# Four conditional layers on one core: a new order of all engines from batch 6 on, and batch 5's residual and output on other engines

## The chip, the cores and the metric

The kernel runs on one core of a Trainium2 chip. The time is that of one launch on the device in microseconds (us); of several runs the median is given. One further execution was taken by the hardware profiler; all rows come from it. The engines are named as in the profile: PE (TensorE, with PEld for its weight loads), DVE (VectorE), ACT (ScalarE), POOL (GpSimd) and SP (SyncE, which here only issues transfers).

## The reference

A sequence `x` of 8 batches, 256 tokens of 256 values, goes through four layers, each added to its input. Which weights a batch uses comes from four small tables of ids.

```python
def _L0(x, cat_ids, W, b):
    return einsum('bsd,bdh->bsh', x, W[cat_ids]) + b[cat_ids][:, None, :]

def _L1(hidden, W1, b1, v, prompt_type_ids):
    attn_in = tanh(einsum('bsd,da->bsa', hidden, W1) + b1)
    scores = einsum('bsa,a->bs', attn_in, v)
    masked_scores = where(mask, scores[:, None, :], NEG_INF)   # mask: l<=j, l>=j or l!=j, by type
    p = softmax(masked_scores, axis=-1)
    return einsum('bjl,bld->bjd', p, hidden) / mask.sum(-1)[..., None]

def _L2(x, subject_id, weight, bias):
    return einsum('bnh,boh->bno', x, weight[subject_id]) + bias[subject_id][:, None, :]

def _L3(hidden, ids, down_w, down_b, up_w, up_b, ln_g, ln_b):
    z = relu(einsum('bsh,bhk->bsk', hidden, down_w[ids]) + down_b[ids][:, None])
    y = hidden + einsum('bsk,bkh->bsh', z, up_w[ids]) + up_b[ids][:, None]
    mu, var = y.mean(-1), y.var(-1)
    return (y - mu) * rsqrt(var + 1e-5) * ln_g[ids][:, None] + ln_b[ids][:, None]

x = x + _L0(x); x = x + _L1(x); x = x + _L2(x); x = x + _L3(x)
```

## The kernel before

Everything is float32. A batch is worked on as a whole, in tiles of 128 partitions: either feature-major (`x1_fm`, `x3_fm`: 2 blocks of 128 features by 256 tokens) or token-major (`v_tm`, `x3_tm`, `n_tm`: 2 blocks of 128 tokens by 256 features). Batches are numbered 0 to 7, and `LAST` is 7. A name with a number in brackets below, such as x3(5), is the step or tile of that batch.

Each engine has its own program, written out by hand as a list of calls of small functions; an engine takes its instructions strictly in that order, and semaphores hold an instruction until what it reads is there or what it overwrites has been read. The engines work on four batches at once. In turn b of the loop, PE computes layer 0 of batch b+2, the token blocks (values and attention inputs) of b, the pooling and the down projection of b-2, and the up projection of b-3.

The steps of one batch, in the order of its data, with the line of each:

- PE `l0` (L306), DVE `x1` (L460): layer 0. PE `token_block` s = 0, 1 (L317) into `ps_v`.
- DVE `score_bias` (L465), ACT `score_tanh` (L669), DVE `score_sums` (L471), ACT `copy_v` (L673), PE `score_rows` (L328).
- DVE `block_maxima` (L477, L481) and `row_maxima` (L487); ACT `key_exps` (L678), `row_exps` (L684), `other_exps` (L689); PE `key_sum_rows` (L335).
- DVE `row_sums` (L495), `row_sums_inverse` (L500), `row_denominators` (L504), `normalise_weights` (L508), `normalise_probs` (L512); PE `transpose_probs` (L342, L345); ACT `copy_probs` (L694).
- PE `pool` (L356), ACT `own_rows` (L700), DVE `x3` (L519): the input of layer 3, feature-major.
- PE `adapter_down` (L366) into `ps_sd`, DVE `bottleneck_bias` (L525, tile `zbias`), ACT `bottleneck_relu` (L705, tile `z_fm`).
- PE `x3_to_tm` (L377) turns x3 into `ps_y`, where PE `adapter_up` (L403) then adds the up projection. Between the two, x3 itself has to be read out of `ps_y`, for the outer residual. For batches 0 to 4 ACT's `copy_x3` (L709) does that, and POOL's `output_residual` (L830) adds the row `ln_b - up_b`; for 5 and 6 DVE's `residual` (L556) does both in one instruction of 512 columns.
- DVE `y_stats`, `y_mean_var`, `y_var_eps` (L530, L535, L539), POOL `y_rstd` (L834), DVE `y_shift` (L577, tile `nmean`), ACT `y_normalise` (L714, tile `n_tm`), POOL `scale` (L843) and `output_sum` (L854), both in two instructions of 256 columns, then the store by SP.
- Batch 6 is finished by DVE instead: `centre` (L561) and `vector_out` (L571). Batch 7 has the same two steps, per half, with its statistics split in halves (L543, L547, L551) and its residual turned by PE into a bank of its own.

`ps_y` is one bank, and the next batch's `x3_to_tm` waits until `y_normalise` has read it. `x3` (DVE) reads `ps_t` and `ps_p`, which `transpose_probs` and `pool` of the next batch overwrite. `n_tm` and `scaled` have two buffers, `out_tm` three, `x3c` four. What comes after the loop over b = 0 to 6 (layer 0 is over by then) is written out, call by call, for each engine.

Of the kernel before, what the change touches and what calls it, by code (L numbers as in the profile page):

```python
# [7 lines left out]
ALU = mybir.AluOpType  # L8
# [6 lines left out]
P = 128  # L15
# [29 lines left out]

DRAIN = LAST - 2


def build(nc, x_first, xT, w0, w2, w3, rows, ids, out):
    with ExitStack() as ctx:  # L50
# [175 lines left out]
        def _(sp):  # L226
# [58 lines left out]
            for b in range(3, BATCHES):  # L285
                load_gc(b, i3[b])
            for b in range(LAST - 1):
                store(b)
            sp.wait_ge(vector_out_ready, TB)
            sp.dma_start(out[LAST - 1, :, :, :], out_dve[LAST - 1][:, :, :]).then_inc(stored[(LAST - 1) % 3], 16)  # L290
# [7 lines left out]
        def _(pe):  # L298
# [113 lines left out]
            for b in range(LAST):  # L412
                B, C, D = 0 <= b - 1, 0 <= b - 2, 0 <= b - 3
                token_block(b, 0)
                if D:
                    adapter_up(b - 3)
                if C:
                    key_sum_rows(b - 1)
                    pool(b - 2)
                token_block(b, 1)  # L420
                if b == 1:
                    key_sum_rows(0)
                if C:
                    adapter_down(b - 2)
                if b + 2 < BATCHES:
                    l0(b + 2)
                if B:
                    transpose_probs(b - 1)
                if C:
                    x3_to_tm(b - 2)  # L430
                score_rows(b)
            adapter_up(LAST - 3)
            key_sum_rows(LAST - 1)
            pool(LAST - 2)
            token_block(LAST, 0)
# [20 lines left out]
        def _(dve):  # L456
# [107 lines left out]
            def vector_out(b, s):  # L564
# [4 lines left out]
                else:  # L569
# [96 lines left out]
        def _(act):  # L666
# [111 lines left out]
        def _(pool):  # L778
# [66 lines left out]
            def output_sum(b):  # L845
                if b < DRAIN:
                    pool.wait_ge(x3c_ready, all_of(b, TB))
                else:
                    pool.wait_ge(residual_ready, all_of(b - DRAIN))
                if b >= 3:  # L850
# [85 lines left out]
```

## Time and profile before

| | before |
|---|---|
| median of 3 runs | 86.64 us (86.17 to 86.69) |
| time of the profiled execution | 86.26 us |
| its span in the trace | 84.5 us |
| PE busy | 73.6 us, 384 matmuls |
| DVE busy | 57.9 us, 268 instructions |
| ACT busy | 42.4 us, 131 |
| POOL busy | 42.3 us, 94 |
| mean granted clock of PE | 0.982 of full speed |

The span counts from the first to the last record of the trace; 1.8 us of the profiled execution's time lie outside it. Busy time is the sum over an engine's instructions, which can overlap by some hundredths of a microsecond, as an instruction may begin while the one before it writes its last results. A wait is the idle time of an engine just before an instruction, with the instruction that released it. PE computes a float32 matmul in two passes, so the trace shows two rows for one instruction of the program. All times within the run are in us from the span's start.

### The profile page before, as it was taken

Reading aid. Unit: us, or ns where it says so; the run is one execution under the profiler, and the core shown is the slowest. Engines: PE = TensorE matmul, PEld = TensorE weight load, DVE = VectorE, ACT = ScalarE, POOL = GpSimd, SP = SyncE. Lnnn points to the kernel's source line nnn. Section 1 sums busy time; section 2 is a strip of 40 time slices with the busy share of each in tenths; the row PEclk is TensorE's granted clock in tenths of the full one; section 3 lists DMA queues with packets and bytes.
Section 4 is the critical chain, followed back from the end, with each engine's and each line's share of the span. In section 5 each row is a group of like instructions: output and inputs, shape, how many; then the busy total and the mean of one; then the engine's idle time right before and its main releaser. Section 6 shows DMA issues by size and latency. Waiting matters only on the chain.

```text
span 84.5 us, 1614 instructions
## 1 busy us (share of the span) xinstructions
PE 73.6 (87%) x384; PEld 58.8 (70%) x384; DVE 57.9 (69%) x268; ACT 42.4 (50%) x131; POOL 42.3 (50%) x94
## 2 busy tenths in 40 slices
PE   4999999997999999999999999987699956759900
PEld 4998877765869778986889688944587744647600
DVE  0100535869397789679867978793799899379990
ACT  0000064536806772975598378819866894442000
POOL 6420417543100565897398439646965036019820
PEclk9999999999999999999999999999999999999975
DMA  0888899997999999972003000300030000300072
GB/s 0 246 256 209 262 343 406 393 390 209 246 266 246 390 405 398 388 282 89 0 8 124 0 0 0 124 4 0 0 124 0 0 0 8 124 0 0 0 274 98
DMA packets 7098, 13.34 MB, mean 158 GB/s; under 512 B 802, under 2 KB 1058, under 8 KB 7090
## 3 DMA queue, kind: packets, MB, share of 16 engines
q1 hardware_dynamic: 5776, 10.73, 37.6%
q10 hardware_dynamic: 1314, 2.52, 8.9%
q8 instruction: 3, 0.05, 0.3%
q14 instruction: 5, 0.04, 0.1%
HBM read 11.13 MB, written 2.11 MB: 157 GB/s over the span
## 4 chain that ended last, share of the span: by engine, by line
PE 48%; DVE 18%; SPq 12%; DMA 7%; issue 6%; ACT 5%; POOL 1%; DVEq 0%
PE ps_v L317 14%; PE ps_l L306 8%; PE ps_y L403 7%; DMA wt_sb<-w_dram 7%; PE ps_p L356 6%; PE ps_sd L366 6%; SPq L219 4%; DVE x_fm L519 3%; PE ps_y L377 3%; DVE stats L530 3%; SPq L228 3%; ACT n_tm L714 2%; DVE out_dve L571 2%; DVE centred L561 2%; SPq L246 2%
## 5 line engine op out<-in xcount | busy, mean ns | idle before, releaser
L317 PE MATMUL ps_v<-wt_sb,x_fm 128*128 128x320 f32 x64 | 19.5, 435 | 0.3 <-POOL wt_sb L818 0.3
L317 PEld LDWEIGHTS ps_v<-wt_sb,x_fm 128*128 128x128 f32 x64 | 11.2, 190 | 3.7 <-POOL wt_sb L818 0.5
L843 POOL TENSOR_TENSOR scaled<-n_tm,gc_sb 128x256 f32<-128x256 f32 x12 | 8.5, 730 | 7.7 <-ACT n_tm L714 7.7
L306 PE MATMUL ps_l<-x_fm,w_sb 128*128 128x256 f32 x48 | 11.4, 381 | 0.0
L366 PE MATMUL ps_sd<-x_fm,wt_sb 128*128 128x257 f32 x32 | 9.0, 403 | 2.0 <-DVE x_fm L519 2.0
L834 POOL TENSOR_TENSOR rstd<-veps,half_neg 128x2 f32<-128x2 f32 x7 | 4.9, 702 | 11.1 <-DVE veps L539 11.1
L830 POOL TENSOR_TENSOR x3c<-x_tm,gc_sb 128x256 f32<-128x256 f32 x10 | 7.1, 729 | 6.5 <-ACT x_tm L709 6.5
L519 DVE SCALAR_TENSOR_TENSOR x_fm<-ps_t,ps_p,own 128x128 f32<-128x128 f32 x32 | 9.2, 349 | 1.4 <-ACT own L700 1.4
L306 PEld LDWEIGHTS ps_l<-x_fm,w_sb 128*128 128x128 f32 x48 | 9.0, 190 | 1.3
L818 POOL TENSOR_TENSOR wt_sb<-wt_sb,ident 128x256 f32<-128x256 f32 x8 | 5.8, 726 | 7.7 <-DMA wt_sb<-w_dram 7.7
L356 PE MATMUL ps_p<-prob_t,v_tm 128*128 128x129 f32 x64 | 9.0, 284 | 0.0
L854 POOL TENSOR_TENSOR out_tm<-scaled,x3c 128x256 f32<-128x256 f32 x12 | 8.8, 758 | 0.0
L366 PEld LDWEIGHTS ps_sd<-x_fm,wt_sb 128*128 128x128 f32 x32 | 4.9, 188 | 5.5 <-issue 4.1
L403 PE MATMUL ps_y<-wt_sb,z_fm 128*128 128x256 f32 x28 | 7.4, 386 | 1.5 <-ACT x_tm L709 0.8
L700 ACT ACTIVATE own<-ps_p,shift 128x256 f32<-128x256 f32 x16 | 6.8, 471 | 2.4 <-PE ps_p L356 1.9
L356 PEld LDWEIGHTS ps_p<-prob_t,v_tm 128*128 128x128 f32 x64 | 7.9, 192 | 0.1
L669 ACT ACTIVATE ps_v<-pre 128x128 f32<-128x128 f32 x8 | 2.2, 281 | 10.9 <-DVE pre L465 10.8
L530 DVE BATCH_NORM_STATS2 stats<-ps_y 128x6 f32<-128x256 f32 x14 | 5.3, 423 | 3.3 <-PE ps_y L403 3.3
L684 ACT ACTIVATE prob<-nmasked,nmax 128x128 f32<-128x128 f32 x16 | 6.3, 394 | 2.0 <-DVE nmax L487 2.0
L460 DVE SCALAR_TENSOR_TENSOR x_fm<-ps_l,w_sb,x_fm 128x256 f32<-128x256 f32 x12 | 5.3, 480 | 2.9 <-PE ps_l L306 2.9
L403 PEld LDWEIGHTS ps_y<-wt_sb,z_fm 128*128 128x128 f32 x28 | 5.1, 189 | 3.2 <-issue 1.4
L740 ACT ACT_TABLE_LOAD x1 | 1.3, 1283 | 11.3 <-issue 11.3
(86 smaller groups left out, 137.5 us busy)
## 6 DMA issues: line engine op xcount, KB each, us to landing
wt_sb<-w_dram SPq DMA_DIRECT2D x8, 257.5 KB, 6.3
w_sb<-w_dram SPq DMA_DIRECT2D x8, 257.0 KB, 5.3
gc_sb<-table_dram SPq DMA_DIRECT2D x8, 256.0 KB, 6.9
wt_sb<-w_dram SPq DMA_DIRECT2D x5, 321.0 KB, 5.5
out_dram<-out_tm SPq DMA_DIRECT2D x6, 256.0 KB, 2.0
x_fm<-xT_dram ACTq DMA_DIRECT2D x4, 256.0 KB, 5.0
wt_sb<-w_dram ACTq DMA_DIRECT2D x3, 321.0 KB, 5.7
x_fm<-xT_dram SPq DMA_DIRECT2D x3, 256.0 KB, 5.8
```

Source lines behind the costliest of these rows:

```text
L306: mm = nc.tensor.matmul(l0_bank[b][:, m * SEQ:(m + 1) * SEQ], w0_sb[b][:, k * DIM + m * P:k * DIM + (m + 1) * P], x0_fm[b][:, k, :], start ...
L317: mm = nc.tensor.matmul(ps_v[:, s * 512:s * 512 + V_COLS], x1_fm[b][:, k, s * P:(s + 1) * P], wt_sb[b][:, k * V_COLS:(k + 1) * V_COLS], st ...
L356: mm = nc.tensor.matmul(pooled[m][:, j, :], v_tm[b][:, j, m * P:(m + 1) * P], prob_t[b][:, j, 0:P + 1], start=True, stop=True)
L366: mm = nc.tensor.matmul(down, wt_sb[b][:, WD + k * BOT:WD + (k + 1) * BOT], x3_fm[b][:, k, :], start=(k == 0), stop=(k == CH - 1))
L403: nc.tensor.matmul(y_blocks[b][s], z_fm[b][:, s * P:(s + 1) * P], wt_sb[b][:, WU:WU + DIM], start=False, stop=True, skip_group_check=True) ...
L519: nc.vector.scalar_tensor_tensor(x3_fm[b][:, m, j * P:(j + 1) * P], weight_rows[:, j * P:(j + 1) * P], pooled[m][:, 1 - j, P:P + 1], own[b ...
L530: nc.vector.bn_stats(stats[b][:, s, :], y_blocks[b][s]).then_inc(stats_ready, 1)
L684: nc.scalar.activation(prob[b][:, j, :], nmasked[b][:, j, :], ACT.Exp, bias=nmax[b][:, j:j + 1], scale=-1.0, accum_out=psum_row[b][:, j:j ...
L700: nc.scalar.activation(own[b][:, m, :].rearrange("p (j n) -> p j n", j=TB), pooled[m][:, :, 0:P], ACT.Identity, bias=shift[b][:, m:m + 1]) ...
L830: nc.gpsimd.tensor_tensor(x3c[b][:, s, :], x3_tm[b][:, s, :], gc_sb[b][:, DIM:2 * DIM], ALU.add).then_inc(x3c_ready, 1)
L843: nc.gpsimd.tensor_tensor(scaled[b][:, s, :], n_tm[b][:, s, :], gc_sb[b][:, 0:DIM], ALU.mult).then_inc(scaled_ready, 1)
L854: nc.gpsimd.tensor_tensor(out_tm[b][:, s, :], scaled[b][:, s, :], x3c[b][:, s, :], ALU.add).then_inc(out_ready, 1)
```

## The change

From batch 6 on, PE, DVE, ACT and POOL take their steps in another order: turn 6 of the loop is written out too on DVE and ACT, and POOL's and PE's lists are rewritten. `DRAIN`, the first batch whose x3 is read out of `ps_y` by DVE's `residual`, goes from 5 to 6. So batch 5's x3 is copied by ACT and its residual formed by POOL, as for batches 0 to 4. The scaling and the sum of batch 5's output go from POOL to DVE: `vector_scale` and `vector_sum`, each one instruction over 512 columns with both inputs in SBUF.

```diff
-DRAIN = LAST - 2
+DRAIN = LAST - 1
...
-            for b in range(LAST - 1):
+            for b in range(LAST - 2):
                 store(b)
+            sp.wait_ge(vector_sum_ready, 1)
+            sp.dma_start(out[LAST - 2, :, :, :], out_tm[LAST - 2][:, :, :]).then_inc(stored[(LAST - 2) % 3], 16)
...
             def key_sum_rows(b):
                 pe.wait_ge(ekey_ready, all_of(b))
-                if b > 1:
+                if b == LAST - 1:
+                    pe.wait_ge(x3fm_ready, all_of(b - 1, TB * CH))
+                elif b > 1:
                     pe.wait_ge(x3fm_ready, all_of(b - 2, TB * CH))
...
+            def vector_scale(b):
+                dve.wait_ge(gc_in[b], 16)
+                dve.wait_ge(ntm_ready, all_of(b, TB))
+                dve.wait_ge(out_ready, all_of(b - 2, TB))
+                nc.vector.tensor_tensor(scaled[b][:, :, :], n_tm[b][:, :, :],
+                                        gc_sb[b][:, 0:DIM].rearrange("p (o d) -> p o d", o=1).to_broadcast([P, TB, DIM]),
+                                        ALU.mult).then_inc(vector_scaled, 1)
+
+            def vector_sum(b):
+                dve.wait_ge(vector_scaled, 1)
+                dve.wait_ge(x3c_ready, all_of(b, TB))
+                dve.wait_ge(stored[b % 3], 16 * (b // 3))
+                nc.vector.tensor_tensor(out_tm[b][:, :, :], scaled[b][:, :, :], x3c[b][:, :, :], ALU.add).then_inc(vector_sum_ready, 1)
...
-            x3_to_tm(LAST - 1)
+            transpose_probs(LAST)
+            x3_to_tm(LAST - 1)
-            transpose_probs(LAST)
+            pool(LAST)
             adapter_up(LAST - 1)
-            pool(LAST)
...
             y_rstd(LAST - 3)
             scale(LAST - 3)
+            output_residual(LAST - 2)
             y_rstd(LAST - 2)
             output_sum(LAST - 3)
             y_rstd(LAST - 1)
-            scale(LAST - 2)
-            output_sum(LAST - 2)
```

The instructions of ACT in turn 6 of the loop, before, from the pooled rows of batch 4 (`own`) to the exponentials of batch 6 (`ps_v<-pre` is the tanh of batch 6, `n_tm` the normalised tokens of batch 3, `z_fm` and `x_tm` belong to batch 4, `v_tm` to 6, `prob_t<-ps_t` to 5):

```order
L700 ACTIVATE own<-ps_p,shift 128x256 x2
L669 ACTIVATE ps_v<-pre 128x2x64
L714 ACTIVATE n_tm<-ps_y,nmean,rstd 128x256 x2
L705 ACTIVATE z_fm<-ps_sd,zbias 128x256
L673 COPY v_tm<-ps_v 128x512
L694 COPY prob_t<-ps_t 128x2x128
L709 COPY x_tm<-ps_y 128x512
L678 ACTIVATE prob_t<-nscore,nbmax 128x1 x2
```

And the same stretch after:

```order
L741 ACTIVATE own<-ps_p,shift 128x256 x2
L755 ACTIVATE n_tm<-ps_y,nmean,rstd 128x256 x2
L710 ACTIVATE ps_v<-pre 128x2x64
L746 ACTIVATE z_fm<-ps_sd,zbias 128x256
L750 COPY x_tm<-ps_y 128x512
L714 COPY v_tm<-ps_v 128x512
L735 COPY prob_t<-ps_t 128x2x128
L719 ACTIVATE prob_t<-nscore,nbmax 128x1 x2
```

The normalisation has moved ahead of the tanh, and the copy of x3 from last to the place behind `z_fm`.

DVE before, from the statistics of batch 5 (first row) to the output of batch 6; the first `x_fm` row is x3(6), `nmean` is the shift of batch 5, `x3c<-ps_y` the residual of batch 6, the second `x_fm` row x3(7):

```order
L539 TENSOR_SCALAR veps<-meanvar 128x2
L519 SCALAR_TENSOR_TENSOR x_fm<-ps_t,ps_p,own 128x128 x4
L577 SCALAR_TENSOR_TENSOR nmean<-meanvar,rstd 128x2
L495 SCALAR_TENSOR_TENSOR rowsum<-ps_p,wother,psum_row 128x1 x2
L500 RECIPROCAL ps_p<-rowsum 128x2
...
L525 TENSOR_TENSOR zbias<-wt_sb,ps_sd 128x1
L556 TENSOR_TENSOR x3c<-ps_y,gc_sb 128x512
L530 BN_STATS stats<-ps_y 128x6 x2
L535 BN_AGGR meanvar<-stats 128x2 x2
L539 TENSOR_SCALAR veps<-meanvar 128x2
L519 SCALAR_TENSOR_TENSOR x_fm<-ps_t,ps_p,own 128x128 x4
```

And after, where `scaled` and `out_tm` belong to batch 5:

```order
L530 SCALAR_TENSOR_TENSOR x_fm<-ps_t,ps_p,own 128x128 x4
L506 SCALAR_TENSOR_TENSOR rowsum<-ps_p,wother,psum_row 128x1 x2
L511 RECIPROCAL ps_p<-rowsum 128x2
L602 SCALAR_TENSOR_TENSOR nmean<-meanvar,rstd 128x2
...
L536 TENSOR_TENSOR zbias<-wt_sb,ps_sd 128x1
L590 TENSOR_TENSOR scaled<-n_tm,gc_sb 128x512
L567 TENSOR_TENSOR x3c<-ps_y,gc_sb 128x512
L598 TENSOR_TENSOR out_tm<-scaled,x3c 128x512
L530 SCALAR_TENSOR_TENSOR x_fm<-ps_t,ps_p,own 128x128 x4
L541 BN_STATS stats<-ps_y 128x6 x2
```

The shift of batch 5 now stands behind the row sums and their inverse, the two new instructions stand around the residual of batch 6, and x3(7) is ahead of the statistics of batch 6. Elsewhere on DVE, batch 5's `residual` is gone, `bottleneck_bias` of 4 and 5 and the shift of batch 3 come earlier, and `score_bias` of 6 and 7 stands ahead of the row sums of 5 and 6.

## Rows read from the trace of the kernel before

**Rows 1.** The page: busy us by engine (share of the span); engines' shares of the last chain.

```profile
PE 73.6 (87%) x384; PEld 58.8 (70%) x384; DVE 57.9 (69%) x268; ACT 42.4 (50%) x131; POOL 42.3 (50%) x94
...
PE 48%; DVE 18%; SPq 12%; DMA 7%; issue 6%; ACT 5%; POOL 1%; DVEq 0%
```

**Rows 2.** Timeline, first stage: start, length, engine, line, operation; in brackets idle before.

```profile
54.81 1.15 DVE L519 SCALAR_TENSOR_TENSOR x_fm<-ps_t,ps_p,own 128x128 f32<-128x128 f32 x4
...
57.04 0.28 ACT L669 ACTIVATE ps_v<-pre 128x128 f32<-128x128 f32 x1 [1.88 <-DVE pre L465]
57.26 1.00 ACT L714 ACTIVATE n_tm<-ps_y,nmean,rstd 128x256 f32<-128x256 f32 x2
...
57.88 1.41 POOL L843 TENSOR_TENSOR scaled<-n_tm,gc_sb 128x256 f32<-128x256 f32 x2 [1.99 <-ACT n_tm L714]
...
58.31 0.65 PE L377 MATMUL ps_y<-ident,x_fm 128*128 128x128 f32 x4 [0.29 <-ACT n_tm L714]
...
59.24 0.62 ACT L709 COPY x_tm<-ps_y 128x512 f32<-128x512 f32 x1
...
60.00 1.10 PE L403 MATMUL ps_y<-wt_sb,z_fm 128*128 128x256 f32 x4 [0.82 <-ACT x_tm L709]
...
62.22 0.17 DVE L539 TENSOR_SCALAR veps<-meanvar 128x2 f32<-128x2 f32 x1
```

**Rows 3.** Timeline, second stage, to the up projection of batch 5.

```profile
62.05 2.32 PE L317 MATMUL ps_v<-wt_sb,x_fm 128*128 128x320 f32 x8
...
63.51 0.34 DVE L495 SCALAR_TENSOR_TENSOR rowsum<-ps_p,wother,psum_row 128x1 f32<-128x1 f32 x2
...
64.41 0.29 DVE L465 TENSOR_TENSOR pre<-ps_v,first_sb 128x128 f32<-128x128 f32 x1
...
65.08 0.60 PE L377 MATMUL ps_y<-ident,x_fm 128*128 128x128 f32 x4
...
65.57 0.43 PE L328 MATMUL ps_l<-ident,nscore 128*128 128x128 f32 x2
...
65.79 0.69 DVE L556 TENSOR_TENSOR x3c<-ps_y,gc_sb 128x512 f32<-128x512 f32 x1 [0.21 <-PE ps_y L377]
...
66.39 0.41 DVE L477 TENSOR_REDUCE nbmax<-ps_l 128x2 f32<-128x256 f32 x1
...
66.62 1.10 PE L403 MATMUL ps_y<-wt_sb,z_fm 128*128 128x256 f32 x4 [0.19 <-DVE x3c L556]
```

**Rows 4.** Timeline, last stage, to the statistics of batch 7.

```profile
67.76 0.76 DVE L530 BATCH_NORM_STATS2 stats<-ps_y 128x6 f32<-128x256 f32 x2
...
69.00 1.15 DVE L519 SCALAR_TENSOR_TENSOR x_fm<-ps_t,ps_p,own 128x128 f32<-128x128 f32 x4
...
69.74 1.40 POOL L854 TENSOR_TENSOR out_tm<-scaled,x3c 128x256 f32<-128x256 f32 x2
...
70.06 0.42 DVE L577 SCALAR_TENSOR_TENSOR nmean<-meanvar,rstd 128x2 f32<-128x2 f32 x1
...
72.35 0.69 DVE L556 TENSOR_TENSOR x3c<-ps_y,gc_sb 128x512 f32<-128x512 f32 x1 [0.42 <-PE ps_y L377]
...
74.33 0.76 DVE L530 BATCH_NORM_STATS2 stats<-ps_y 128x6 f32<-128x256 f32 x2 [1.28 <-PE ps_y L403]
...
76.54 0.86 DVE L561 SCALAR_TENSOR_TENSOR centred<-ps_y,meanvar,gc_sb 128x256 f32<-128x256 f32 x2
...
77.53 1.36 DVE L571 SCALAR_TENSOR_TENSOR out_dve<-centred,rstd,x3c 128x256 f32<-128x256 f32 x2
...
77.70 1.77 POOL L854 TENSOR_TENSOR out_tm<-scaled,x3c 128x256 f32<-128x256 f32 x2
...
78.87 0.43 DVE L543 BATCH_NORM_STATS2 stats<-ps_v 128x6 f32<-128x256 f32 x1
```

**Rows 5.** Durations of one line's instructions: ns min/median/max, first and last start.

```profile
L577 DVE SCALAR_TENSOR_TENSOR nmean<-meanvar,rstd x6: 149/150/423, 32.5 to 70.1; 128x2 f32<-128x2 f32 x6
...
L571 DVE SCALAR_TENSOR_TENSOR out_dve<-centred,rstd,x3c x2: 489/717/945, 77.5 to 77.9; 128x256 f32<-128x256 f32 x2
```

More of the change, by code:

```diff
@@ L195, in build @@
         vector_out_ready = sem("vector_out_ready")
+        vector_scaled = sem("vector_scaled")
+        vector_sum_ready = sem("vector_sum_ready")
         tanh_ready = sem("tanh_ready")
@@ L426, in _ @@
                     l0(b + 2)
-                if B:
+                if b == LAST - 1:
+                    x3_to_tm(b - 2)
+                    score_rows(b)
                     transpose_probs(b - 1)
-                if C:
-                    x3_to_tm(b - 2)
-                score_rows(b)
+                else:
+                    if B:
+                        transpose_probs(b - 1)
+                    if C:
+                        x3_to_tm(b - 2)
+                    score_rows(b)
             adapter_up(LAST - 3)
-            key_sum_rows(LAST - 1)
             pool(LAST - 2)
@@ L436, in _ @@
             token_block(LAST, 1)
+            key_sum_rows(LAST - 1)
             adapter_down(LAST - 2)
@@ L591, in _ @@
             dve.wait_ge(ident_ps_ready, 1)
-            for b in range(LAST):
+            for b in range(LAST - 1):
                 B, C, D = 0 <= b - 1, 0 <= b - 2, 0 <= b - 3
@@ L619, in _ @@
                     bias_rows()
+            y_stats(LAST - 4)
+            y_mean_var(LAST - 4)
+            y_var_eps(LAST - 4)
+            x3(LAST - 3)
+            y_shift(LAST - 4)
+            score_bias(LAST - 1)
+            row_sums(LAST - 2)
+            row_sums_inverse(LAST - 2)
+            bottleneck_bias(LAST - 3)
+            row_denominators(LAST - 2)
+            normalise_weights(LAST - 2)
+            score_sums(LAST - 1)
+            normalise_probs(LAST - 2)
+            block_maxima(LAST - 1)
+            row_maxima(LAST - 1)
             y_stats(LAST - 3)
@@ L624, in _ @@
             y_shift(LAST - 3)
+            score_bias(LAST)
             row_sums(LAST - 1)
@@ L628, in _ @@
             normalise_weights(LAST - 1)
-            score_bias(LAST)
+            bottleneck_bias(LAST - 2)
+            score_sums(LAST)
             normalise_probs(LAST - 1)
-            score_sums(LAST)
-            bottleneck_bias(LAST - 2)
-            residual(LAST - 2)
             block_maxima(LAST)
@@ L639, in _ @@
             x3(LAST - 1)
-            y_shift(LAST - 2)
             row_sums(LAST)
             row_sums_inverse(LAST)
+            y_shift(LAST - 2)
             row_denominators(LAST)
@@ L646, in _ @@
             bottleneck_bias(LAST - 1)
+            vector_scale(LAST - 2)
             residual(LAST - 1)
+            vector_sum(LAST - 2)
+            x3(LAST)
             y_stats(LAST - 1)
@@ L650, in _ @@
             y_var_eps(LAST - 1)
-            x3(LAST)
+            bottleneck_bias(LAST)
             for s in range(TB):
                 centre(LAST - 1, s)
-            bottleneck_bias(LAST)
             for s in range(TB):
@@ L740, in _ @@
             nc.scalar.activation(table_warm[:, :], ones[:, 0:1], ACT.Exp)
-            for b in range(LAST):
+            for b in range(LAST - 1):
                 B, C, D = 0 <= b - 1, 0 <= b - 2, 0 <= b - 3
@@ L758, in _ @@
                 other_exps(b)
+            own_rows(LAST - 3)
+            y_normalise(LAST - 4)
+            score_tanh(LAST - 1)
+            bottleneck_relu(LAST - 3)
+            copy_x3(LAST - 3)
+            copy_v(LAST - 1)
+            copy_probs(LAST - 2)
+            key_exps(LAST - 1)
+            row_exps(LAST - 1)
             own_rows(LAST - 2)
+            other_exps(LAST - 1)
             y_normalise(LAST - 3)
@@ L762, in _ @@
             bottleneck_relu(LAST - 2)
+            copy_x3(LAST - 2)
             copy_v(LAST)
@@ L845, in output_sum @@
             def output_sum(b):
[L846 to L849, printed above, removed]
+                pool.wait_ge(x3c_ready, all_of(b, TB))
                 if b >= 3:
```

## Prediction, before the changed kernel was run

> **What bounds the kernel now.** I read the page's busy shares first: TensorE (PE) is busy for 73.6 of 84.5 us, and the chain that ended last is 48% PE and 18% VectorE (DVE) [rows 1]. An average of that kind hides where the change sits, so I went on to the timeline from 54 us on, which is what every edit touches. PE has waits there, and three spots mark the stages: the start of the up projection (PE L403) of batch 4 at 60.00 and of batch 5 at 66.62, and DVE's statistics of batch 7 at 78.87 [rows 2 to 4].
>
> In the first stage the tokens of batch 3 hold everything. ScalarE (ACT) does the tanh of batch 6 first, at 57.04, after 1.88 us idle, and only then normalises batch 3 (57.26 to 58.26); PE's turn of x3(4) into ps_y can start only behind that, at 58.31; ACT then copies z, v, probabilities and at last x3 (59.24 to 59.86), and the up projection of batch 4 starts at 60.00 [rows 2]. In the second stage PE runs without a gap until the turn of x3(5) at 65.08; then DVE's residual of batch 5 (65.79 to 66.48) stands ahead of both up projection 5 and the block maxima of batch 7 (66.39) [rows 3]. In the last stage DVE is the engine that carries the end: from the statistics of batch 5 at 67.76 to those of batch 7 at 78.87 (11.11 us) it rests before the residual of batch 6 (0.42) and before statistics 6 (1.28), and a shift of 0.15 and an output pass of 0.48 are stretched to 0.42 and 0.94 while GpSimd (POOL) runs its sums [rows 4, 5]. From 78.87 on nothing is changed, so whatever statistics 7 gain, the end gains.
>
> **The change, first stage.** ACT's new order puts normalise(3) ahead of tanh(6), and copies x3(4) right behind z(4), ahead of v and probabilities. DVE's x3(4) runs from 54.81 to 55.96 as before [rows 2]; the shift of batch 3 now comes straight behind it (issue at 55.87, 0.15 long by [rows 5]), so 56.02. Normalise(3): 56.06 to 57.06 (1.00). Turn of x3(4): 57.12 + 0.65 = 57.77. Copy of x3: 57.81 + 0.62 = 58.43. Up projection 4, which before started 0.14 behind that copy: 58.57 instead of 60.00 [rows 2]. **Gain 1.4.** The side branches are in time: tanh(6) follows at 57.0 and z(4) at about 57.2 to 57.7, before the copy. The transposes of the probabilities of batch 5, put behind the scores of batch 6, end near 58.5; if they were late, their 0.4 us would show. The copies of v(6) and probabilities(5) follow in about 0.9 us, by 59.3, before pool(5) at 59.4. POOL is the tight one: scale(3), sums(3) and residual(4) are six instructions of about 0.7 (two took 1.41 from 57.88 on), 4.15 us in all, and now start near 56.70 and end near 60.85, while the variance of batch 4 is ready at 60.96 (2.39 behind the start of up 4: 60.00, 62.39) [rows 2]; behind that the shift of batch 4 has another 0.5 us to spare.
>
> **Second stage.** PE's work from up 4 to the turn of x3(5) is the same (5.08 us, 60.00 to 65.08 [rows 2, 3]); key_sum_rows(6) only moves inside it, and its reader, row_sums(6), stands behind score_bias(7), which waits for the token blocks anyway. So the turn is at 63.65. On DVE the bottleneck bias of batch 5 now comes ahead of score sums, and the residual of 0.69 is gone from the path to the block maxima of batch 7. Token blocks 7, which ended 4.37 behind the start of up 4 (64.37), end at 62.94. From there DVE has the score bias (0.2), row sums to weights (0.90: 63.51 to 64.41) and zbias(5) (0.1) to 64.2, then the score sums (0.35); the score transposes take 0.43 and their handover 0.1, all with small handovers of 0.04: block maxima at 65.10 instead of 66.39. Up projection 5 waits for ACT's z(5) (0.4, from 64.2) and copy of x3(5) (0.62) instead of the one residual of 0.69: near 65.3, not 66.62. From block maxima to statistics 5 it took 1.37 (66.39 to 67.76), so statistics 5 come at 66.47 instead of 67.76 [rows 3, 4]; up 5 ends just ahead (65.3 + 1.1). **Gain 1.3.** So 0.1 is given back here.
>
> **Last stage, counted on DVE from 66.47.** Statistics to x3(6) take 1.24 and x3(6) 1.06 (67.76, 69.00, 70.06): 68.77. Row sums and inverse now stand ahead of the shift, about 0.44 (0.34 [rows 3] and 0.1 to hand on): shift(5) asks at 69.21. POOL's sums(4) start 0.74 behind the start of x3(6) (69.00, 69.74), so at 68.45, and run two of 0.70 to 69.85; the border between them lies at 69.15 [rows 4]. Before, the shift came during the first sum and ended at 70.48, just behind the end of that sum. Now it comes when the second has just begun. I take it that it waits that one out: 69.92, a gain of only 0.56 here. Normalise(5): 69.96 to 70.98. Vector_scale(5) needs both halves of it: 71.02. It and vector_sum(5) are the new operations: 512 columns, both inputs in SBUF. The trace has no such row. Its nearest is the residual, 512 columns from PSUM and SBUF, 0.69 long, with the next instruction 0.60 behind it (65.79, 66.39) [rows 3]. From above it is bounded by the output pass of 256 columns with x3c, two SBUF inputs, 0.49, so twice 0.98 [rows 5]; from below 0.60, since no DVE row has fewer ns a column. I take 0.60 each, nearest in shape, and because at 256 columns an input in PSUM makes hardly a difference (centring, two in 0.86 [rows 4], against 0.49 for one with both in SBUF). So residual(6) could start at 71.62 but waits for the turn of x3(6) (71.08 to 71.73): 71.84; vector_sum 72.44; x3(7) 73.04 instead of near 75.5 (1.16 behind statistics 6). Its inputs (0.9 from the shift to the last normalised probabilities, 0.8 for the transposes and their copy, 0.6 for the first half of pool(7), 0.5 for ACT's own rows, all rough) come near 72.8, just ahead, since transposes 7 and pool(7) are ahead of the turn of x3(6) and of up 6 now. Statistics 6 then follow x3(7) with no wait (1.06: 74.10); up 6 is over by 73.9. Then 1.24 to the end of veps, 0.08 for zbias(7), 0.78 for centring (0.86 with its tail [rows 4]): 76.20; output 6 twice 0.40 (77.5, 77.9 [rows 5]), now alone: 77.00 for statistics 7 (up 7, behind z(7) at 75.9, gives its first half by 76.6). **Against 78.87: gain 1.9.** The 1.70 us of idle in front of residual 6 and statistics 6 has been filled with 1.2 us of new passes, and the 0.46 that output 6 lost to POOL is gone, since POOL's scale(5) and sums(5) (77.70 to 79.47) are gone too [rows 4].
>
> The store of batch 5 waits on another semaphore and is issued near 73, not behind the sums that end at 79.47; the last stores are issued as before behind the last output, so no term. 86.26 - 1.87 = 84.4 us, against the profiled execution's own 86.26; its median of three is 86.64, and that much more would make 84.8 of it. I stay with 84.4, since the one wait I charge in full (shift 5) can only be cheaper.
>
> The Trainium skill ("SBUF — State Buffer", section "Who interferes with whom") says that a VectorE instruction with two SBUF inputs and a GpSimd instruction that reads SBUF exclude each other for the whole instruction, whichever started first. By that rule shift(5) pays 0.6 us as charged, and the two new passes stay free of it only while GpSimd rests, as here from 69.9 to the variance of batch 6 at 75.3. Were the port shared instead, shift 5 would lose 0.1 or 0.2 and the sum would be near 83.9; the stretched rows (0.42, 0.94) agree with the rule.
>
> **Rivals.**
> *Shift 5 slips between POOL's two sums* (or lies ahead of both). It misses the border by 0.06 us, which is less than I can count. Then it ends at about 69.35, everything behind it is up to 0.5 earlier: 83.9. Chance 0.25.
> *The first-stage gain stays out.* Should another input hold up 4, such as POOL's residual(4) making rstd(4) over 0.6 late, or ACT's order giving it back at the copy of v, 1.3 of the 1.87 is lost: 85.7. For it speaks that POOL has 0.1 to spare; against it, that each of ACT's inputs has its row. Chance 0.08.
> *The two passes are dear.* DVE has hardly 0.5 us of rest left behind 66.5, so each ns on it moves the end. At 0.98 each the sum is 85.2; at the dearest row, two of 0.945 [rows 5] for each pass, 1.89 against 0.60, it is 84.4 + 2.6 = 87.0, slower than before. From 1.53 us a pass on there is no gain. That takes POOL reading at the same time, or less than half the residual's rate. Nothing of POOL lies there by the order. Chance 0.10 for near 85.2, 0.03 for 87.0 and beyond.
> *The sum as it stands*, 84.4, within 84.1 to 84.8: chance 0.54.
>
> **How the numbers follow.** About 1% is what a measurement of this kernel can tell. Faster than 85.77 are the sum, the slip, the dear passes at 0.98 and half of the lost first stage: 0.93, of which I take 0.03 off for a wait that no row shows. Within 1%: the rest of the lost stage and such a wait, 0.07. Slower 0.03. The range 83.6 to 85.5 holds the slip, the sum and the passes at 0.98, and leaves out the rest.
>
> **What would show it.** Right: normalise(3) near 56.1, up 4 near 58.6, block maxima 7 near 65.1, shift 5 stretched to some 0.7, the two new passes (L590 and L598 of the changed kernel) near 0.69, x3(7) near 73.0, statistics 6 with no idle ahead, both output-6 passes near 0.49. Wrong: a rest on DVE over 0.3 us behind 71 us, L590 or L598 over 1 us, PE waiting over 0.3 us in front of up 4 other than for x3's copy, or rstd(4) late behind residual(4).

## The result, and the profile after

Over six runs each the changed kernel took 84.41 us (84.0 to 85.04) and the kernel before 86.56 us (86.12 to 87.84). The ratio is 0.976, with a 95% interval of 0.9722 to 0.9797: faster by 2.4%. This ratio and those of the table below leave out the executions that were over 1.5% above the fastest of their kernel, such as the one of 87.84 us here. The profiled execution took 84.37 us, its span is 82.6 us. Forecast were 84.4 us, with a range of 83.6 to 85.5.

The page of the changed kernel, busy times by engine and the shares of the last chain, against [rows 1]:

```profile
PE 74.1 (90%) x384; PEld 58.9 (71%) x384; DVE 58.7 (71%) x269; ACT 42.5 (51%) x132; POOL 40.6 (49%) x92
...
PE 63%; DVE 21%; ACT 9%; issue 3%; POOL 0%; DVEq 0%; POOLq 0%
```

The busy sums hardly moved: DVE has 0.8 us more, POOL 1.7 less. What changed is when things are done. The timeline of the changed kernel, first stage, against [rows 2]:

```profile
55.11 1.14 DVE L530 SCALAR_TENSOR_TENSOR x_fm<-ps_t,ps_p,own 128x128 f32<-128x128 f32 x4
...
56.36 1.02 ACT L755 ACTIVATE n_tm<-ps_y,nmean,rstd 128x256 f32<-128x256 f32 x2 [0.89 <-DVE nmean L602]
...
58.12 0.59 ACT L750 COPY x_tm<-ps_y 128x512 f32<-128x512 f32 x1 [0.18 <-PE ps_y L383]
...
58.85 1.10 PE L409 MATMUL ps_y<-wt_sb,z_fm 128*128 128x256 f32 x4
...
61.32 0.70 POOL L886 TENSOR_TENSOR rstd<-veps,half_neg 128x2 f32<-128x2 f32 x1 [0.17 <-DVE veps L550]
```

x3(4) starts at 55.11 here and at 54.81 in the profile before, though nothing ahead of it was edited; in the other profiles shown below it lies anywhere from 54.49 to 55.26. So I measure from x3(4) on. Up projection 4 comes 3.74 us behind it, where it took 5.19: 1.45 us gained. Normalise(3) starts 1.25 us behind x3(4), where it took 2.45: that is 1.20 of it, and the copy of x3 behind z(4) is the rest. POOL, the tight one, had 0.17 us of rest ahead of rstd(4), the reciprocal deviation of batch 4.

The second stage, against [rows 3]:

```profile
60.68 2.32 PE L321 MATMUL ps_v<-wt_sb,x_fm 128*128 128x320 f32 x8
...
62.84 0.28 PE L341 MATMUL ps_p<-prob_t,ones 128*128 128x2 f32 x2
...
63.04 0.29 DVE L476 TENSOR_TENSOR pre<-ps_v,first_sb 128x128 f32<-128x128 f32 x1 [0.69 <-PE ps_v L321]
...
63.93 0.60 PE L383 MATMUL ps_y<-ident,x_fm 128*128 128x128 f32 x4
...
65.17 0.42 DVE L488 TENSOR_REDUCE nbmax<-ps_l 128x2 f32<-128x256 f32 x1
...
65.43 1.09 PE L409 MATMUL ps_y<-wt_sb,z_fm 128*128 128x256 f32 x4
```

Token blocks 7 end at 63.00, 4.15 us behind up projection 4 and not 4.37, with the key sums of batch 6 (62.84, the `ps_p<-prob_t,ones` row) now behind them. Block maxima 7 come 6.32 us behind up 4, before 6.39: nothing of the first stage's gain is given back.

The last stage, against [rows 4]:

```profile
66.55 0.76 DVE L541 BATCH_NORM_STATS2 stats<-ps_y 128x6 f32<-128x256 f32 x2
...
67.79 1.15 DVE L530 SCALAR_TENSOR_TENSOR x_fm<-ps_t,ps_p,own 128x128 f32<-128x128 f32 x4
...
68.55 1.41 POOL L903 TENSOR_TENSOR out_tm<-scaled,x3c 128x256 f32<-128x256 f32 x2
...
69.30 0.67 DVE L602 SCALAR_TENSOR_TENSOR nmean<-meanvar,rstd 128x2 f32<-128x2 f32 x1
...
70.08 0.16 DVE L519 TENSOR_TENSOR wother_n<-ps_p,wother 128x2 f32<-128x2 f32 x1
...
71.12 0.69 DVE L590 TENSOR_TENSOR scaled<-n_tm,gc_sb 128x512 f32<-128x512 f32 x1 [0.28 <-issue]
...
71.85 0.69 DVE L567 TENSOR_TENSOR x3c<-ps_y,gc_sb 128x512 f32<-128x512 f32 x1
72.45 0.68 DVE L598 TENSOR_TENSOR out_tm<-scaled,x3c 128x512 f32<-128x512 f32 x1
...
73.05 1.14 DVE L530 SCALAR_TENSOR_TENSOR x_fm<-ps_t,ps_p,own 128x128 f32<-128x128 f32 x4
...
74.11 0.75 DVE L541 BATCH_NORM_STATS2 stats<-ps_y 128x6 f32<-128x256 f32 x2
...
76.21 0.88 DVE L582 SCALAR_TENSOR_TENSOR out_dve<-centred,rstd,x3c 128x256 f32<-128x256 f32 x2
...
77.01 0.42 DVE L554 BATCH_NORM_STATS2 stats<-ps_v 128x6 f32<-128x256 f32 x1
```

The shift of batch 5 asks at 69.30 and ends at 69.97, just where POOL's second sum ends (68.55 + 1.41 = 69.96). The two new passes take 0.69 and 0.68. The statistics of batch 6 no longer have a wait ahead of them, and the two output passes of batch 6 take 0.88 together, before 1.36. From statistics 5 to statistics 7 it is 10.46 us, before 11.11: 0.65 gained.

Together: from x3(4) to the statistics of batch 7 it took 24.06 us before (54.81 to 78.87) and takes 21.90 now (55.11 to 77.01). The gain is 2.16 us: 1.45 + 0.07 + 0.65, less 0.01 between block maxima 7 and statistics 5. This distance, called **D** below, is what the experiments are read by. The run's time says the same with more noise: a tenth or two of a microsecond is lost in its scatter, while D repeats to 0.01 us in the two kernels that were profiled twice without a fall of the clock (21.90 and 21.89, 21.42 and 21.43).

### The profile page after: what moved, and what is told of

Read it like the earlier page. It is cut to its first block, busy times and chain, and to the rows that moved or that the text cites. A ratio compares the mean times of both kernels' runs of the same rounds, so it can differ in the third digit from the quotient of the medians.

```text
span 82.6 us, 1615 instructions
## 1 busy us (share of the span) xinstructions
PE 74.1 (90%) x384; PEld 58.9 (71%) x384; DVE 58.7 (71%) x269; ACT 42.5 (51%) x132; POOL 40.6 (49%) x92
## 4 chain that ended last, share of the span: by engine, by line
PE 63%; DVE 21%; ACT 9%; issue 3%; POOL 0%; DVEq 0%; POOLq 0%
PE ps_v L321 17%; PE ps_l L310 13%; PE ps_y L414 7%; PE ps_p L362 6%; PE ps_y L409 5%; PE ps_sd L372 5%; DVE x_fm L530 3%; PE ps_y L383 3%; DVE centred L572 2%; PE ps_y L310 2%; ACT prob L725 2%; ACT n_tm L755 2%; DVE stats L541 2%; DVE out_dve L582 2%; PE ps_sd L332 2%
## 5 line engine op out<-in xcount | busy, mean ns | idle before, releaser
L882 POOL TENSOR_TENSOR x3c<-x_tm,gc_sb 128x256 f32<-128x256 f32 x12 | 8.5, 730 | 7.9 <-DMA gc_sb<-table_dram 6.9
L895 POOL TENSOR_TENSOR scaled<-n_tm,gc_sb 128x256 f32<-128x256 f32 x10 | 7.1, 728 | 6.5 <-ACT n_tm L755 6.5
L755 ACT ACTIVATE n_tm<-ps_y,nmean,rstd 128x256 f32<-128x256 f32 x12 | 6.1, 555 | 3.0 <-DVE nmean L602 3.0
L903 POOL TENSOR_TENSOR out_tm<-scaled,x3c 128x256 f32<-128x256 f32 x10 | 7.0, 728 | 0.0
```

Source lines behind the costliest of these rows:

```text
L755: nc.scalar.activation(n_tm[b][:, s, :], ps_y[:, s * DIM:(s + 1) * DIM], ACT.Identity, scale=rstd[b][:, s:s + 1], bias=nmean[b][:, s:s + 1 ...
L882: nc.gpsimd.tensor_tensor(x3c[b][:, s, :], x3_tm[b][:, s, :], gc_sb[b][:, DIM:2 * DIM], ALU.add).then_inc(x3c_ready, 1)
L895: nc.gpsimd.tensor_tensor(scaled[b][:, s, :], n_tm[b][:, s, :], gc_sb[b][:, 0:DIM], ALU.mult).then_inc(scaled_ready, 1)
L903: nc.gpsimd.tensor_tensor(out_tm[b][:, s, :], scaled[b][:, s, :], x3c[b][:, s, :], ALU.add).then_inc(out_ready, 1)
```

## The experiments

The theory: (1) the order of turn 6 bought 1.4 us, up to the up projection of batch 4; (2) behind the block maxima of batch 7 DVE carries the end, so each ns of its work or waits counts; (3) the long shift is DVE standing still for POOL's sum, as the two exclude each other. The rivals are that the first stage is hidden and the last stage is all; that PE or ACT carries the end and DVE's passes lie in a wait; and that the shift is slow for another reason. Ratios are to the kernel before, timed on the same chip in turn, with 95% intervals.

| kernel | median us | ratio | D us |
|---|---|---|---|
| before | 86.56 | 1 | 24.06 |
| changed | 84.41 | 0.976 (0.9722 to 0.9797) | 21.90 |
| turn 6 in the old order | 85.4 | 0.9909 (0.9876 to 0.9942) | 23.36 |
| key sums back | 84.89 | 0.9832 (0.978 to 0.9884) | 23.38, clock halved in part |
| shift 5 first | 83.9 | 0.9766 (0.9711 to 0.982) | 21.80 |
| sums(4) early | 83.47 | 0.9712 (0.9664 to 0.9761) | 21.42 |
| batch 5 the old way | 85.74 | 0.9921 (0.9887 to 0.9956) | 24.25, clock halved in part |
| sums early and shift first | 83.71 | 0.971 (0.9676 to 0.9744) | 21.50 |
| an extra pass on DVE | 84.66 | 0.9806 (0.9769 to 0.9843) | 22.37 |
| sums(4) held back | 84.01 | 0.9739 (0.9697 to 0.978) | 21.82 |
| sums early, batch 5's output by POOL | 83.62 | 0.9708 (0.9671 to 0.9745) | 21.44 |
| changed, again | 84.02 | 0.9748 (0.972 to 0.9775) | 21.89 |
| sums(4) early, again | 83.35 | 0.9681 (0.9649 to 0.9712) | 21.43 |
| batch 5 the old way, again | 85.47 | 0.9914 (0.9876 to 0.9952) | 23.18 |

**Turn 6 in the old order.** On DVE and PE turn 6 goes back too; the edit on ACT:

```diff
             own_rows(LAST - 3)
-            y_normalise(LAST - 4)
             score_tanh(LAST - 1)
+            y_normalise(LAST - 4)
             bottleneck_relu(LAST - 3)
-            copy_x3(LAST - 3)
             copy_v(LAST - 1)
             copy_probs(LAST - 2)
+            copy_x3(LAST - 3)
```

> The changed kernel, but turn 6 of PE, DVE and ACT stands in its old order (tanh(6) ahead of normalise(3), the copy of x3(4) last). Theory (the first stage bought 1.4 us of the 2.16 that the traces show from x3(4) to the statistics of batch 7): up projection 4 starts 4.9 to 5.2 us behind x3(4) instead of 3.74, statistics 7 come 1.3 to 1.4 later, the time is near 85.8 us. Rival (the first stage is hidden anyway, the gain is all in the last stage): within 0.3 us of the changed kernel, 84.4 to 84.7.

ACT and PE in its timeline; x3(4) starts at 54.76:

```profile
56.98 0.28 ACT L705 ACTIVATE ps_v<-pre 128x128 f32<-128x128 f32 x1 [1.88 <-DVE pre L471]
57.20 1.00 ACT L750 ACTIVATE n_tm<-ps_y,nmean,rstd 128x256 f32<-128x256 f32 x2
...
59.19 0.62 ACT L745 COPY x_tm<-ps_y 128x512 f32<-128x512 f32 x1
...
59.95 1.10 PE L409 MATMUL ps_y<-wt_sb,z_fm 128*128 128x256 f32 x4 [0.82 <-ACT x_tm L745]
```

Up projection 4 is 5.19 us behind x3(4) again, and D is 23.36: 1.46 of the 2.16 us are gone. The hidden-stage rival falls. Two thirds of the gain are this stage. Normalise(3) and the copy of x3(4) were taken back together, so their shares (1.20 and 0.25) are read from the rows and not tested one by one.

**Key sums back ahead of the token blocks.**

```diff
             adapter_up(LAST - 3)
+            key_sum_rows(LAST - 1)
             pool(LAST - 2)
             token_block(LAST, 0)
             token_block(LAST, 1)
-            key_sum_rows(LAST - 1)
```

> The changed kernel, but key_sum_rows(6) stands ahead of pool(5) again, and so ahead of the token blocks of batch 7. Theory (the 0.22 us that the second stage gained beyond the prediction is this step, whose matmuls no longer stand ahead of the token blocks that DVE waits for): block maxima 7 come 6.5 us behind up projection 4 instead of 6.32, the end is 0.15 to 0.25 later, about 84.6. Rival (the step was hidden and the 0.22 comes from DVE's own order): 6.32 stays, 84.4.

ACT's key exponentials and PE in its timeline, from up projection 4 on:

```profile
58.24 1.10 PE L407 MATMUL ps_y<-wt_sb,z_fm 128*128 128x256 f32 x4
...
58.73 0.50 ACT L717 ACTIVATE prob_t<-nscore,nbmax 128x1 f32<-128x1 f32 x2
...
59.28 0.38 PE L339 MATMUL ps_p<-prob_t,ones 128*128 128x2 f32 x2
...
60.50 2.32 PE L321 MATMUL ps_v<-wt_sb,x_fm 128*128 128x320 f32 x8
```

The key sums read ACT's exponentials, which end at 59.23, and with up projection 4 this early PE stands in front of them. Token blocks 7 end 4.58 us behind up 4 (changed kernel 4.15), and block maxima 7 come 6.71 behind it (64.95) and not 6.32. So the step is worth 0.39, more than the 0.2 that was expected, and the rival in which it is hidden falls: its place pays because the first stage got shorter. D of this profile can't be used past that point, since the clock fell (below).

**Shift 5 ahead of the row sums.**

```diff
+            y_shift(LAST - 2)
             row_sums(LAST)
             row_sums_inverse(LAST)
-            y_shift(LAST - 2)
```

> The changed kernel, but the shift of batch 5 stands ahead of row_sums(7) again, so it asks at about 68.86, within POOL's first sum of batch 4, and not 0.04 us behind the start of the second. Theory (a DVE instruction with two inputs in SBUF waits out the POOL instruction that it meets, then goes ahead of the next): the shift is 0.4 to 0.5 long and over at 69.35, normalise(5) starts 0.6 earlier; but x3(7) hangs on DVE's later steps and ACT's own rows too, so the end gains only 0.1 to 0.3 (84.1 to 84.3). Rival (the whole 0.6 is worth its length at the end): 83.8. Rival (the shift is slow for another reason than POOL): it stays near 0.67 and the time at 84.4.

POOL's sums and DVE in its timeline:

```profile
68.69 1.41 POOL L903 TENSOR_TENSOR out_tm<-scaled,x3c 128x256 f32<-128x256 f32 x2
...
69.00 0.45 DVE L602 SCALAR_TENSOR_TENSOR nmean<-meanvar,rstd 128x2 f32<-128x2 f32 x1
...
70.14 0.16 DVE L519 TENSOR_TENSOR wother_n<-ps_p,wother 128x2 f32<-128x2 f32 x1
...
71.86 0.69 DVE L567 TENSOR_TENSOR x3c<-ps_y,gc_sb 128x512 f32<-128x512 f32 x1 [0.38 <-PE ps_y L383]
```

The shift meets the first sum and ends at 69.45, near the border of the two (68.69 + 0.7). It is over 1.51 us behind the start of x3(6) (67.94), against 2.18 in the changed kernel (67.79, 69.97), so normalise(5) comes 0.67 earlier; but D falls by only 0.10. The residual of batch 6 waits 0.38 for PE instead: its turn of x3(6) stands behind the transposes of the probabilities of batch 7. Those hang on DVE's weights (`wother_n`), which come 14.88 us behind x3(4) against 14.97, 0.09 earlier. DVE stood still for 0.30 and not 0.52, but 0.13 of the difference is lost again: the instruction that reads the inverse of the row sums now follows it directly and starts 0.21 behind it, where the shift, which does not read it, started 0.08 behind it. The rival that gives the whole 0.6 to the end falls. The run's time can't tell here (ratio 0.9766 against 0.976 and 0.9748).

**POOL's sums(4) early.**

```diff
             scale(LAST - 3)
+            output_sum(LAST - 3)
             output_residual(LAST - 2)
             y_rstd(LAST - 2)
-            output_sum(LAST - 3)
             y_rstd(LAST - 1)
```

> The changed kernel, but POOL adds output 4 (two sums) straight behind scale(4), in its idle time ahead of the residual of batch 5, and not behind rstd(5). Nothing of POOL then runs while DVE asks for shift 5. Theory: the shift takes 0.15 instead of 0.67, everything behind it on DVE is 0.5 earlier, near 83.9; residual 5 and rstd(5) are moved by under 0.5, since rstd(5) had 1.06 us of idle ahead of it. Rival (the residual now ends too late, and rstd(5) is late by as much as the wait that is removed): 84.4 or more. Rival (the shift is slow for another reason): 0.67 stays, 84.4.

> The kernel with POOL's sums(4) early, timed again on the same chip as the changed kernel. Theory: 21.4 us and 0.4 to 0.6 faster than the changed kernel, 83.7 to 84.0. Rival (the gain was between two chips): no difference.

> The changed kernel itself, timed again on the chip of the kernels beside it, as their base. Theory: 21.9 us from x3(4) to statistics 7, time 84.2 to 84.5.

POOL, DVE and ACT in the timeline of the second one:

```profile
63.78 1.41 POOL L903 TENSOR_TENSOR out_tm<-scaled,x3c 128x256 f32<-128x256 f32 x2
...
65.15 1.43 POOL L882 TENSOR_TENSOR x3c<-x_tm,gc_sb 128x256 f32<-128x256 f32 x2
...
67.26 0.70 POOL L886 TENSOR_TENSOR rstd<-veps,half_neg 128x2 f32<-128x2 f32 x1 [0.69 <-DVE veps L550]
...
68.69 0.15 DVE L602 SCALAR_TENSOR_TENSOR nmean<-meanvar,rstd 128x2 f32<-128x2 f32 x1
...
71.46 0.86 ACT L741 ACTIVATE own<-ps_p,shift 128x256 f32<-128x256 f32 x2 [0.86 <-PE ps_p L362]
...
71.97 1.15 DVE L530 SCALAR_TENSOR_TENSOR x_fm<-ps_t,ps_p,own 128x128 f32<-128x128 f32 x4
```

With no POOL instruction in its way the same shift, at the same place in DVE's order, takes 0.15. D is 21.42 and 21.43, against 21.90 and 21.89: 0.46 to 0.48 less. On one chip, in turn, the changed kernel took 84.02 us and this one 83.35, both some 0.2 to 0.4 below what was expected, and 0.67 apart. It beats both kernels. rstd(5) still has 0.69 us of rest ahead of it. The rival that the shift is slow for another reason falls.

**Both of these.** The last two edits together.

> Both of the last two: POOL's sums(4) early, and shift 5 ahead of row_sums(7). The shift then takes 0.15 and is over 1 us earlier than in the changed kernel. Theory (behind that, x3(7) hangs on DVE's own work and on ACT's own rows behind pool(7), so the second half finds nothing more to gain): 21.4 to 21.5 us from x3(4) to statistics 7, as with the early sums alone, and the same time within 0.2 us. Rival (normalise(5) still holds the path): 0.3 less again, 21.1.

D is 21.50, not below 21.43. With nothing of POOL there, the early place of the shift gains nothing and costs 0.07: DVE's weights of batch 7 come 14.59 us behind x3(4) against 14.52 without it. So x3(7) waits for what hangs on the probabilities, PE's turn of x3(6) with DVE's work behind it and ACT's own rows, and not for normalise(5).

**An extra pass on DVE.**

```diff
+                nc.vector.tensor_tensor(spare[:, :, :], n_tm[b][:, :, :],
+                                        gc_sb[b][:, 0:DIM].rearrange("p (o d) -> p o d", o=1).to_broadcast([P, TB, DIM]),
+                                        ALU.mult)
                 nc.vector.tensor_tensor(scaled[b][:, :, :], n_tm[b][:, :, :],
```

> The changed kernel with vector_scale(5) done twice, the first time into a tile that nobody reads. Theory (DVE carries the end, with 0.13 us to spare between vector_scale and the residual of batch 6): of the 0.60 us, 0.47 come out at the end; 22.37 us from x3(4) to statistics 7, time near 84.9. Rival (the passes lie in a wait and PE or ACT carries the end): at most 0.1, 84.4.

D is 22.37: plus 0.47 for a pass of 0.60, to the hundredth what the 0.13 us of slack in front of the residual leaves of it. So work added to DVE here reaches the end, and the rival with the passes in a wait falls. It does not follow that work taken away gains as much; the last experiment asks for that.

**POOL's sums(4) held back into the new passes.**

```diff
             y_rstd(LAST - 2)
+            pool.wait_ge(ntm_ready, all_of(LAST - 2, TB))
             output_sum(LAST - 3)
```

> The changed kernel, but POOL holds sums(4) back until normalise(5) is done, which is when vector_scale(5) starts. Shift 5 then meets no POOL instruction (0.15 long, 0.5 us earlier), and the new passes meet both sums. Theory (the instructions exclude each other; DVE's handover is the quicker one, 0.04 against 0.08): vector_scale goes first and the first sum is stretched to 1.3; vector_sum meets the second and is stretched to 1.1 to 1.3; the 0.5 gained is lost again, 21.9 to 22.1 us from x3(4) to statistics 7, 84.4 to 84.6. Rival (they share, or only small instructions suffer): both passes stay under 0.8, 21.4 us, 83.9.

POOL's sums and DVE's three passes of 512 columns in its timeline:

```profile
70.33 1.86 POOL L903 TENSOR_TENSOR out_tm<-scaled,x3c 128x256 f32<-128x256 f32 x2 [2.00 <-ACT n_tm L755]
70.34 1.26 DVE L590 TENSOR_TENSOR scaled<-n_tm,gc_sb 128x512 f32<-128x512 f32 x1 [0.22 <-issue]
...
71.53 0.68 DVE L567 TENSOR_TENSOR x3c<-ps_y,gc_sb 128x512 f32<-128x512 f32 x1
...
72.13 0.68 DVE L598 TENSOR_TENSOR out_tm<-scaled,x3c 128x512 f32<-128x512 f32 x1
```

The expected tie went to the other side: POOL began 0.01 us earlier, and vector_scale waited its first sum out (1.26 instead of 0.69). POOL's second sum then stood still for the rest of vector_scale (1.86 for the two, alone 1.41) and was over at 72.19, about when vector_sum began (72.13); so that met next to nothing. The neighbour with one input in PSUM (0.68) was not touched. D is 21.82: 0.52 won at the shift, 0.57 lost at the pass less its slack of 0.13, which leaves the 0.08 measured. The sharing rival falls, and so does my guess of who goes first.

**Batch 5 finished the old way, in the new order.** DVE's residual ahead of block maxima 7 and POOL's scale(5) and sums(5) come back; both new passes, ACT's copy of x3(5) and POOL's residual of batch 5 go.

> The changed kernel's order, but batch 5 is finished in the old way: DVE's residual of 512 columns ahead of the block maxima of batch 7, POOL's scale(5) and sums(5), no vector_scale and vector_sum. Theory: DVE loses 1.2 us of passes but has to wait for up projection 6 again, takes 0.5 longer to the block maxima of batch 7, and its output passes of batch 6 meet POOL's sums(5) (one of them 0.9 to 1.1 long). From x3(4) to the statistics of batch 7: 23.2 to 23.5 us against 21.90, time near 85.8. Rival (two passes less on the engine that carries the end is a gain): under 21.5, 84.0 or less. Rival (batch 5's split makes no difference once the order is new): 21.9, 84.4.

> The new order with batch 5 finished in the old way, once more, for a profile in which PE's clock does not fall behind 70 us. Theory: with the clock at its upper level 23.2 to 23.5 us from x3(4) to statistics 7 against 21.9, of which 0.7 to 1.0 by output 6 meeting POOL's scale(5) and sums(5), the rest by DVE waiting for up projection 6. Rival (the 24.25 of the first profile was the split's own price and not the clock's): 24.2 again.

The first profile can't be read for D, as the clock fell in it; the second can. In its timeline:

```profile
72.08 0.69 DVE L565 TENSOR_TENSOR x3c<-ps_y,gc_sb 128x512 f32<-128x512 f32 x1 [1.01 <-PE ps_y L381]
...
76.32 1.59 POOL L891 TENSOR_TENSOR scaled<-n_tm,gc_sb 128x256 f32<-128x256 f32 x2
76.44 1.75 DVE L580 SCALAR_TENSOR_TENSOR out_dve<-centred,rstd,x3c 128x256 f32<-128x256 f32 x2
```

D is 23.18, 1.28 more than in the changed kernel: 0.45 up to block maxima 7, and 0.87 because output 6 meets POOL's scale(5) (1.75 us for two passes that take 0.88), with 0.04 won between. The fewer-passes rival falls: behind block maxima 7 DVE has 1.2 us less to do (0.6 less in all, as residual 5 comes back ahead of them) and the kernel is slower, as the time saved turns into waits for PE (1.01 us ahead of the residual of batch 6). From statistics 5 to 7 it takes 11.30 us, more than the 11.11 of the kernel before: the new order of the last stage gains nothing as long as POOL's work on batch 5 lies on output 6. The expected wait for up projection 6 was named at the wrong place: it was the turn of x3(6) and the own rows.

**Batch 5's output by POOL, but at a free time.** From the kernel with the sums early:

```diff
             y_rstd(LAST - 2)
+            scale(LAST - 2)
+            output_sum(LAST - 2)
             y_rstd(LAST - 1)
...
-            vector_scale(LAST - 2)
             residual(LAST - 1)
-            vector_sum(LAST - 2)
```

> The kernel with the early sums of batch 4, but scale and sums of batch 5 are POOL's again, straight behind rstd(5), in the 6 us in which POOL had nothing to do; DVE has neither vector_scale nor vector_sum. Theory (x3(7) hangs on ACT's own rows of batch 7 as well, over by 72.05 where x3(7) began at 72.09, so 1.2 us less on DVE turn into idle time ahead of x3(7), and POOL is done before output 6): 21.3 to 21.5 us from x3(4) to statistics 7, the time of the early sums. Rival (DVE alone carries the end): 20.9 us or less, 0.5 faster. Rival (POOL's five instructions collide with DVE's outputs again, as in the kernel before): output 6 stretched to 1.3, 22 us.

Its timeline, POOL's scale(5) and sums(5), and x3(7):

```profile
69.73 1.42 POOL L891 TENSOR_TENSOR scaled<-n_tm,gc_sb 128x256 f32<-128x256 f32 x2 [1.55 <-ACT n_tm L751]
...
71.10 1.42 POOL L899 TENSOR_TENSOR out_tm<-scaled,x3c 128x256 f32<-128x256 f32 x2
...
72.18 1.15 DVE L528 SCALAR_TENSOR_TENSOR x_fm<-ps_t,ps_p,own 128x128 f32<-128x128 f32 x4 [0.54 <-ACT own L737]
```

D is 21.44, the same as with DVE's passes (21.42, 21.43); the run's time on the same chip is 83.62 against 83.35 us, with overlapping intervals. The 1.2 us taken off DVE are idle time now, 0.97 ahead of the residual and 0.54 ahead of x3(7), where ACT's own rows come last. So the move of the scaling and the sum to DVE bought nothing as such; what counts is that they are done before output 6. Point (2) of the theory holds in half: DVE's work up to the probabilities of batch 7 counts, and work added behind them, but not work taken away there.

Three reversals cost 1.46, 0.39 and 1.28 us, 3.13 together, where the whole change gained 2.16: the last two cost more in the new kernel than their stages had gained over the old one (0.07 and 0.65), since they expose waits that the new order would have had without them. Not taken back alone were PE's transposes and pool(7) ahead of the turn of x3(6) and up projection 6, and DVE's x3(7) ahead of statistics 6, so what these are worth stays open.

## Why the prediction was right, and where it was not

**The total** came out, 84.4 against 84.41, but the gain in the traces is 2.16 us where the steps sum to 1.87. The rest is chance: x3(4), which no edit touches, started 0.30 later in this profile. By that luck statistics 7 came at 77.01, forecast 77.00, and block maxima 7 at 65.17, forecast 65.10. The total is better than the sum behind it.

**First stage: right.** Up projection 4 was put 3.76 us behind x3(4); it is 3.74. Taking the order back cost 1.46, where 1.4 was forecast as its gain. POOL was in time by the 0.1 to 0.2 that the count left.

**Second stage: the step on the key sums was wrong.** The text says that key_sum_rows(6) "only moves inside" PE's work, and carries the 4.37 us of the kernel before over to token blocks 7. But the key sums moved from ahead of the token blocks to behind them, so the blocks' reader, DVE's score bias, got them at 4.15, 0.22 earlier. The forecast "0.1 is given back" became a gain of 0.07. Left where they were, the key sums would have cost even 0.39, since the shorter first stage would have had PE wait for ACT's key exponentials. A gain at one place exposes a wait that nothing showed before, and this edit removed it.

**Last stage: right to 0.1.** From statistics 5 to 7 the forecast was 10.53, measured 10.46. The shift was to be over 3.45 us behind statistics 5 and was at 3.42; the miss of the border between the two sums, forecast at 0.06, was 0.05. That POOL's second sum would be waited out is shown by the kernels without it there (0.15). The two new passes are 0.69 and 0.68, and x3(7) starts 0.60 behind vector_sum, the lower of my two bounds; nearest in columns was the better guide than nearest in operands. The output passes of batch 6 are back to 0.88, and 0.87 is lost again when POOL's work lies on them.

The Trainium skill's rule ("SBUF — State Buffer", section "Who interferes with whom") held in each case shown here: with two SBUF inputs DVE waits to the end of the POOL instruction under way (0.67, 0.45, 1.26), POOL waits for DVE (1.86 for 1.41), and the instruction with a PSUM input is left alone (0.68).

**The rival of the slip was mispriced.** It gave the end the full 0.5 us if the shift came earlier. Coming earlier by its place gained 0.10; not standing still at all gained 0.47. Normalise(5) is not the path; DVE's way to the probabilities of batch 7 is. One thing more was missed: with the sums early, 1.2 us less on DVE gain nothing. "Each ns on it moves the end", from the rival of the dear passes, holds for added work in the changed kernel (plus 0.47), not for work taken away, since ACT's own rows for x3(7) come in at nearly the same time.

## What to carry to other kernels

Before moving work to a faster engine, look whether the slow one has a free window: here the time at which POOL's work lay cost 0.5 at the shift and 0.9 at output 6. The first vanishes when POOL adds output 4 in its idle time ahead of the residual of batch 5, the second when it does batch 5's output in the 6 us in which it idles behind rstd(5) (67.96 to 74.34 with the sums early). DVE needs no new instruction for either. When a chain gets shorter, ask of each instruction behind it what else it waited for; a step that must move along can cost 0.4 us if it is left (here the key sums), though it looked hidden before. And when a sum hits the total, compare it stage by stage from a common point, or two misses pass for a hit.

## What the runs showed of the hardware that was not expected

TensorE's granted clock can fall in the middle of the last stage. In the profile of the kernel with the key sums back, the windows view (the stretch and its length, busy us and number of instructions of PE, PEld, DVE, ACT and POOL, then PE's clock as a share of full speed, DMA share, GB/s) has:

```profile
66.00:70.00 4.00, 2.55 (x16) 1.82 (x14) 3.86 (x20) 2.49 (x10) 2.67 (x4) 1.00 0.02 4
70.00:72.00 2.00, 1.80 (x10) 1.53 (x11) 1.30 (x5) 1.45 (x4) 0.00 (x0) 0.73 0.35 131
72.00:74.00 2.00, 2.00 (x10) 1.91 (x10) 1.86 (x4) 0.75 (x2) 0.00 (x0) 0.50 0.00 0
```

and the changed kernel, in the same stretch:

```profile
66.00:70.00 4.00, 2.77 (x17) 1.96 (x15) 3.90 (x18) 2.50 (x10) 2.90 (x5) 1.00 0.01 4
70.00:72.00 2.00, 1.58 (x10) 1.09 (x11) 1.65 (x7) 1.66 (x4) 0.00 (x0) 1.00 0.36 131
72.00:74.00 2.00, 1.98 (x13) 1.55 (x13) 2.00 (x6) 0.86 (x2) 0.00 (x0) 1.00 0.01 3
```

From 72 to 74 us the clock is at 0.50, its lower level (1.2 of 2.4 GHz), behind a stretch in which PE waited much, 1.2 to 1.5 us of 4, in both kernels. x3(7) then waits for the slowed pool(7) and turns; after the 0.39 of the key sums, D is longer by 23.38 - 21.90 - 0.39 = 1.09 us. The same fall is in the first profile of batch 5 the old way, 24.25 against 23.18, 1.07 us. The busy time ahead does not tell the profiles apart: PE was busy for 2.59 of the 4 us in the second profile of the changed kernel, with no fall, and for 2.78 in the first of batch 5 the old way, with one. The fall is no effect of the edits. The second profile of batch 5 the old way is without it. Of the key sums back, two executions with a mean granted clock of 0.965 took 85.26 and 85.28 us, three with 0.981 to 0.995 took 84.3 to 84.52. And the changed kernel's execution of 85.04 us had a mean clock of 0.964, the other five 0.976 to 0.994. In which stretch the clock was lower in the executions without a trace is not known, and what decides whether it comes is left open. A profile that has it can't be used for a difference of half a microsecond.
